# Attention passes: ScalarE copies expanded rows into the ring, POOL's gather adds to them, whole quads are fetched ahead

**Trace summary.** How to read it: one execution, slowest core, us unless ns; L and a number is a source line. 1 busy time by engine, 2 the same in 40 slices (tenths; PEclk the granted TensorE clock), 3 DMA queues, 4 the chain that set the end, 5 groups by cost and what they waited for, 6 DMA issues and landing times. The chain is left out here.

```text
span 6722.3 us, 93000 instructions
## 1 busy us (share of the span) xinstructions
PE 5003.9 (74%) x29088; PEld 3397.1 (51%) x29088; DVE 3109.3 (46%) x7293; ACT 1696.5 (25%) x4273; POOL 2528.0 (38%) x2524
## 2 busy tenths in 40 slices
PE   3555776888887777777898999999999977333333
PEld 2334555777775666666444444444444434333333
DVE  5888996777775666665664212111121123111111
ACT  3007994444443333333101001011010021000000
POOL 0780004666654777776000000000000003777776
PEclk7658998999999999999899999999999987555555
DMA  3458997555543444444673553544535514111112
GB/s 117 153 163 279 326 327 210 144 145 145 145 128 101 124 125 123 126 122 105 227 261 135 193 191 133 195 162 162 195 130 193 195 48 178 49 50 50 49 49 55
DMA packets 460316, 1009.73 MB, mean 150 GB/s; under 512 B 66081, under 2 KB 309718, under 8 KB 449494
## 3 DMA queue, kind: packets, MB, share of 16 engines
q1 hardware_dynamic: 348454, 711.13, 31.4%
q0 software_dynamic: 111536, 293.76, 15.3%
HBM read 768.42 MB, written 236.21 MB: 149 GB/s over the span
## 5 line engine op out<-in xcount | busy, mean ns | idle before, releaser
L1863 POOL DMA_INDIRECT ring<-rows,stage x1428 | 1423.8, 997 | 1203.4 <-ACT stage L1912 607.1
L1718 POOL DMA_INDIRECT ring<-rows,stage x808 | 826.0, 1022 | 2713.4 <-ACT stage L1702 2467.5
L1365 PE MATMUL ps<-strip,trans_part 128*128 128x512 f16 (+1 forms) x8232 | 1606.5, 356 | 23.3 <-DVE trans_part L1282 23.3
L1937 PE MATMUL ps<-here,spread 128*128 x3264 | 940.4, 411 | 456.4 <-DVE ring L1895 423.0
L1365 PEld LDWEIGHTS ps<-strip,trans_part 128*128 128x128 bf16 x8232 | 756.5, 98 | 928.2 <-issue 77.4
L1769 PE MATMUL ps<-ring,mark 128*128 128x128 f32 x1616 | 414.7, 438 | 646.2 <-DMA ring<-rows,stage 645.0
L1937 PEld LDWEIGHTS ps<-here,spread 128*128 128x128 f32 x3264 | 564.9, 193 | 573.2 <-issue 527.8
L1895 DVE TENSOR_TENSOR ring<-ring,ps 128x512 f32<-128x512 f32 x816 | 560.8, 687 | 588.2 <-PE ps L1937 394.7
L1769 PEld LDWEIGHTS ps<-ring,mark 128*128 128x128 f32 x1616 | 357.1, 326 | 703.8 <-issue 703.8
L1955 PE MATMUL ps<-ring,mark 128*128 128x128 f32 x3264 | 686.3, 298 | 0.0
L1274 DVE TENSOR_TENSOR trans<-ps,be 128x512 f32<-128x512 f32 x96 | 66.4, 692 | 1186.7 <-PE ps L1355 1186.7
(11 more groups left out here) (339 smaller groups left out, 5369.0 us busy)
## 6 DMA issues: line engine op xcount, KB each, us to landing
strip<-adj SPq DMA_DIRECT2D x392, 800.0 KB, 4.3
adj<-piece SPq DMA_DIRECT2D x120, 640.0 KB, 4.0
locs<-loc_rows SPq DMA_DIRECT2D x420, 128.0 KB, 3.1
ahead<-ahead_piece SPq DMA_DIRECT2D x125, 320.0 KB, 4.1
back<-back_piece SPq DMA_DIRECT2D x125, 320.0 KB, 4.5
sheet<-ahead SPq DMA_DIRECT2D x25, 1600.0 KB
sheet<-back SPq DMA_DIRECT2D x25, 1600.0 KB
ring<-rows,stage POOLq DMA_INDIRECT x2236, 2.5
```

The source lines that it names most:

```text
L1365: last = eng.matmul(k.ps[:, b, 0:cols], part[:, (step * NW + w) % TABLES, m, t * D:(t + 1) * D], strip[:, at % RING, c0:c0 + cols], start= ...
L1718: eng.indirect_dma_start(ring[:, t, :], None, rows, bass.IndirectOffsetOnAxis(stage[:, t:t + 1], 0)).then_inc(s_full[q], 16)
L1863: eng.indirect_dma_start(ring[:, t, :], None, rows, bass.IndirectOffsetOnAxis(stage[:, t:t + 1], 0)).then_inc(s_full[q], 16)
L1937: last = eng.matmul(hid[:, j, :], spread[:, q, t * P:(t + 1) * P], here[:, bass.ds(cols[t] * 2, W2)], start=True, stop=True)
```

**Timings so far.**

| | us |
|---|---|
| median of 3 runs | 6737.03 (6726.92 to 6743.44) |
| profiled execution | 6724.05, span 6722.3 |
| PE / PEld busy | 5003.9 / 3397.1 |
| DVE / ACT / POOL busy | 3109.3 / 1696.5 / 2528.0 |
| first attention pass, its POOL gathers start | 1056.5 |
| second attention pass, its last scatter starts | 3178.8 |

**Reference program.**

```python
edge_feat = concatenate([h[src], h[dst]], axis=-1)
messages = relu(edge_feat @ msg_W1 + msg_b1) @ msg_W2 + msg_b2
att = sigmoid(relu(edge_feat @ att_W1 + att_b1) @ att_W2 + att_b2)
aggregated = segment_sum(messages * att, dst)
h = _mlp2(concatenate([h, aggregated]), upd_W1, upd_b1, upd_W2, upd_b2) + h + global_repr
```

**Patch.** ScalarE, no longer VectorE, empties `hid`: it copies a pair of expanded tiles into their places in `ring`, four quads ahead (LAG 4 in place of 2). POOL's gather comes after the copy and adds the source rows to it (`compute_op=ALU.add`). VectorE only makes the dots, for all four tiles of a quad in a row. In the first pass the rows fetched early are no longer one tile of each quad but all four tiles of every fourth quad (51 quads); those quads have no gather, and VectorE adds `hid` to them as before. ScalarE's order in a turn is: copy of pair 0 of quad g+4, the index words of quad g+6, sigmoid and four Relus of quad g, copy of pair 1 of quad g+4. TensorE loads a quad's addresses in the middle of an earlier turn, once, into one of six sets of registers. A loop body has 12 turns in place of 6.

```diff
-                tile = (i * QUAD + t) * QUAD
+                tile = i * QUAD * QUAD + t
...
-    def __init__(self, k, eng, table):
-        self.k, self.eng, self.table = k, eng, table
-        self.regs = [eng.alloc_register(f"where_{k.uid()}") for _ in range(2 * QUAD)]
+    def __init__(self, k, eng, table, quads=1):
+        self.eng, self.table = eng, table
+        while len(k.where_regs) < quads:
+            k.where_regs.append([eng.alloc_register(f"where_{k.uid()}") for _ in range(2 * QUAD)])
+        self.sets = k.where_regs[:quads]
 
     def load(self, quad):
 
-        self.eng.load(self.regs, self.table[0:1, bass.ds(quad, 1), :].rearrange("p g j -> p (g j)"))
-        col = [self.eng.snap(r, min_val=0, max_val=(NW - 1) * P) for r in self.regs[:QUAD]]
-        scalar = [self.eng.snap(r, min_val=COL, max_val=COL + 2 * NW - 2) for r in self.regs[QUAD:]]
+        regs = self.sets[quad % len(self.sets)]
+        self.eng.load(regs, self.table[0:1, bass.ds(quad, 1), :].rearrange("p g j -> p (g j)"))
...
-    NQ = 6
-    LAG = 2
-    in_body, bodies = QUAD * NQ, NT // (QUAD * NQ)
+    NQ, LAG, TURNS = 6, 4, 12
+    QUADS = NT // QUAD
+    bodies = QUADS // TURNS
...
+    ahead = lambda turn: early is not None and turn % QUAD == 0
+    gathers = lambda turn, slot: sum(not ahead(t) for t in range(turn + 1) if t % NQ == slot % NQ)
+    staged = lambda turn: sum(not ahead(t) for t in range(turn + 1))
+
+    def landed(i, turn):
+
+        return i * (16 * QUAD * gathers(TURNS - 1, turn)) + 16 * QUAD * gathers(turn, turn)
...
+            def refill(i, turn):
+                quad = early[bass.ds(i * TURNS + turn, QUAD), :, :]
+                eng.dma_start(ring[:, turn % NQ * QUAD:(turn % NQ + 1) * QUAD, :], quad.rearrange("t p c -> p t c"))\
+                   .then_inc(s_early[turn % NQ], 16)
...
+            def gather(i, turn, _):
+                if ahead(turn):
+                    return
+                eng.wait_ge(s_staged, i * staged(TURNS - 1) + staged(turn))
+                for pair in range(2):
+
+                    eng.wait_ge(s_add, i * (2 * TURNS) + (2 * turn + pair + 2))
                     eng.sem_inc(s_go, 1)
-                    for j in gathered:
-                        t = q * QUAD + j
-                        eng.indirect_dma_start(ring[:, t, :], None, rows,
-                                               bass.IndirectOffsetOnAxis(stage[:, t:t + 1], 0)).then_inc(s_full[q], 16)
+                    for t in range(turn % NQ * QUAD + 2 * pair, turn % NQ * QUAD + 2 * pair + 2):
+                        eng.indirect_dma_start(ring[:, t, :], None, rows, bass.IndirectOffsetOnAxis(stage[:, t:t + 1], 0),
+                                               compute_op=ALU.add).then_inc(s_full[turn % NQ], 16)
...
-                    for pair in range(2):
-                        t = q * QUAD + pair * 2
-
-                        eng.wait_ge(s_exp, g * 2 + (pair + 1 + NQ * 2))
-                        eng.tensor_tensor(ring[:, t:t + 2, :], ring[:, t:t + 2, :], hid, ALU.add).then_inc(s_add, 1)
-                        for j in (pair * 2, pair * 2 + 1):
-
-                            eng.wait_ge(s_add, g * 2 + (j // 2 + 2))
-                            t = q * QUAD + j
-                            eng.scalar_tensor_tensor(ring[:, t, D:W2], ring[:, t, D:W2], 0.0, w_att[:, :], ALU.max, ALU.mult,
-                                                     accum_out=dot[:, t:t + 1]).then_inc(s_dot, 1)
...
+            def sum_of(i, turn, pair):
+
+                eng.wait_ge(s_early[turn % NQ], i * 16 + 16 * (turn // TURNS + 1))
+                eng.wait_ge(s_exp, i * (2 * TURNS) + (2 * turn + pair + 1 + 2 * NQ))
+                eng.tensor_tensor(pair_of(turn, pair), pair_of(turn, pair), hid, ALU.add).then_inc(s_add, 1)
+
+            def body(i, turn, done):
+                summed = ahead(turn + LAG) and not done
+                if summed:
+                    sum_of(i, turn + LAG, 0)
+                if ahead(turn):
+                    eng.wait_ge(s_add, i * (2 * TURNS) + (2 * turn + 3))
+                else:
+                    eng.wait_ge(s_full[turn % NQ], landed(i, turn))
+                for j in range(QUAD):
+                    t = turn % NQ * QUAD + j
+                    eng.scalar_tensor_tensor(ring[:, t, D:W2], ring[:, t, D:W2], 0.0, w_att[:, :], ALU.max, ALU.mult,
+                                             accum_out=dot[:, t:t + 1]).then_inc(s_dot, 1)
+                if not done and not (turn + LAG + 1 >= TURNS and i is last):
+                    spread_quad(i, turn + LAG + 1)
+                if not (turn + 1 >= TURNS and i is last):
+                    mark_quad(i, turn + 1)
+                if summed:
+                    sum_of(i, turn + LAG, 1)
...
+            def copy(i, turn, pair):
+
+                eng.wait_ge(s_done, i * TURNS + (turn + 1))
+                eng.wait_ge(s_exp, i * (2 * TURNS) + (2 * turn + pair + 1 + 2 * NQ))
+                eng.activation(pair_of(turn, pair), hid, ACT.Copy).then_inc(s_add, 1)
+
+            def index(i, turn):
+
+                q = turn % NQ
+                eng.activation(stage[:, q * QUAD:(q + 1) * QUAD], words[:, bass.ds((i * TURNS + turn) * QUAD, QUAD), D_SRC],
+                               ACT.Copy).then_inc(s_staged, 1)
+
+            def body(i, turn, done):
+                q = turn % NQ
+                copied = not done and not ahead(turn + LAG)
+                if copied:
+                    copy(i, turn + LAG, 0)
+                if not ahead(turn):
+                    eng.wait_ge(s_full[q], landed(i, turn))
+                if not ahead(turn + NQ):
+                    index(i, turn + NQ)
+                eng.wait_ge(s_dot, i * (TURNS * QUAD) + (turn + 1) * QUAD)
+                eng.activation(att[:, q * QUAD:(q + 1) * QUAD, 0], dot[:, q * QUAD:(q + 1) * QUAD], ACT.Sigmoid,
+                               bias=b_att[:, 0:1]).then_inc(s_att, 1)
+                eng.wait_ge(s_att, i * TURNS + (turn + 1))
+                for j in range(QUAD):
+                    t = q * QUAD + j
+
+                    eng.activation(ring[:, t, 0:D], ring[:, t, 0:D], ACT.Relu, scale=att[:, t, 0:1]).then_inc(s_msg, 1)
+                if copied:
+                    copy(i, turn + LAG, 1)
...
+            def quad(g):
+                more = g + LAG < QUADS
+                now, scalar = found[g]
+                if more:
+                    eng.wait_ge(s_spread, g + (LAG + 1))
+                for j in range(QUAD):
+                    if more and j % 2 == 0:
+                        expand(g + LAG, j // 2)
+                    if j == 0:
+                        eng.wait_ge(s_mark, g + 1)
+                    if j == 2 and g + LAG + 1 < QUADS:
+
+                        found[g + LAG + 1] = tiles.load(g + LAG + 1)
+                    eng.wait_ge(s_msg, g * QUAD + (j + 1))
+                    eng.matmul(k.psf[:, bass.ds(now[j], D)], mark[:, g % NQ, j, :], ring[:, g % NQ * QUAD + j, 0:D],
+                               start=False, stop=False, skip_group_check=True)
+                    done = eng.matmul(k.psf[:, bass.ds(scalar[j], 2)], mark[:, g % NQ, j, :], att[:, g % NQ * QUAD + j, :],
+                                      start=False, stop=False, skip_group_check=True)
+                done.then_inc(s_done, 1)
```

More of the change, by code:

```diff
@@ L66, in __init__ @@
         self.sems, self.used = {}, {}
+        self.where_regs = []
     def sb(self, name, shape, dt=F32, ctx=None):
@@ L1437 @@
 class Where:
-    def __init__(self, k, eng, table):
-        self.k, self.eng, self.table = k, eng, table
-        self.regs = [eng.alloc_register(f"where_{k.uid()}") for _ in range(2 * QUAD)]
+    def __init__(self, k, eng, table, quads=1):
[3 more added lines that the diff above has]
+        self.sets = k.where_regs[:quads]
     def load(self, quad):
-        self.eng.load(self.regs, self.table[0:1, bass.ds(quad, 1), :].rearrange("p g j -> p (g j)"))
-        col = [self.eng.snap(r, min_val=0, max_val=(NW - 1) * P) for r in self.regs[:QUAD]]
-        scalar = [self.eng.snap(r, min_val=COL, max_val=COL + 2 * NW - 2) for r in self.regs[QUAD:]]
+        regs = self.sets[quad % len(self.sets)]
+        self.eng.load(regs, self.table[0:1, bass.ds(quad, 1), :].rearrange("p g j -> p (g j)"))
+        col = [self.eng.snap(r, min_val=0, max_val=(NW - 1) * P) for r in regs[:QUAD]]
+        scalar = [self.eng.snap(r, min_val=COL, max_val=COL + 2 * NW - 2) for r in regs[QUAD:]]
         return col, scalar
@@ L1815, in attention_pass, with every, pair_of @@
     s_here, s_back = k.sem("s_here"), k.sem("s_back")
-    gathered = range(QUAD) if early is None else range(1, QUAD)
-    landed = 16 * len(gathered)
     words = k.by_dst
-    index = lambda t0, n: words[:, bass.ds(t0, n), D_SRC]
     hid = k.ps[:, 7, :].rearrange("p (s c) -> p s c", s=2)
+    ahead = lambda turn: early is not None and turn % QUAD == 0
[3 more added lines that the diff above has]
```

(100 more changed lines are left out.)

**Estimate beforehand.** The prediction took a cycle of TensorE and ScalarE, about 5.65 us per quad, to bound both passes: 224 + 48 us in the first and 67 in the second, some 340 slower, 7,080 us, range 6,920 to 7,300.

**Outcome.** The kernel now needs 13.9% more time.

The changed kernel takes 7,666.29 us (7,660.61 to 7,684.53) against 6,734.02 us for the kernel before (now eight runs): a ratio of 1.1385, 95% interval 1.1372 to 1.1397, 932 us slower. Its profiled execution has a span of 7,671.0 us.

What follows compares the result with a forecast made beforehand.

Steps and rivals of the forecast that it cites:

- the chain of ScalarE and TensorE: Second pass: a quad was to take the 5.65 us cycle in place of POOL's 5.32, 67 us slower over 204 quads.
- an adding gather might cost POOL more: POOL's gather: an accumulating one that costs POOL more would add to the some 340 us; no size given.
- the in-order chain: Both passes: quad g's scatter waits for a Relu behind the copy for quad g+4; about 5.65 us per quad.
- its TensorE terms: In the 5.65 us cycle: one expansion at 1.13 us and three blocks of TensorE at 0.98 each.
- 224 + 48 + 67: Microseconds added: first pass cycle 224, its 51 whole quads 48, second pass cycle 67; some 340 slower in sum.
- The whole quads fetched ahead: First pass, 51 quads: four dots of 0.29 us replace the index in the cycle, about 0.95 more each, 48 us.
- The way to a faster kernel that was named: ScalarE hides behind TensorE: first pass towards 3.91 us per quad, 130 us less, second on POOL; about 6,605 us; faster 0.10.

**Why the prediction was wrong.**

The direction was right and the size was not: forecast were 7,080 us with 7,300 as the upper end, measured 7,666 us. The main causes are two, one for each pass: the second is held by POOL's gather, which the addition made dearer (441 us), and the first by a chain of TensorE and ScalarE, which the lower clock of TensorE made longer (479 us). Together they are 920 of the 932 us.

**The second pass, 441 us: the adding gather.** A gather takes POOL 1.57 us on the mean where a storing one took 1.03, and with the 0.30 us between two of them four make 7.48 us per quad in place of 5.32. The prediction read rightly that POOL already had no pause there, and then priced the pass by the chain of ScalarE and TensorE alone, 204 x (5.65 - 5.32) = 67 us. That an adding gather might cost POOL more stood as a remark, outside the sum. The step that failed is that one: on the one engine that bounds the stage, the changed instruction was carried at the price of the old one. Three runs show the cause. The old kernel, with its gather made to add and a memset for it, took 7,401 us. The changed kernel with ScalarE's and VectorE's order mended took 7,420 us and kept 7.48 us per quad in this pass, and so did the changed kernel with its clock there raised from 0.72 to 0.89 by extra matmuls: neither the order nor the clock holds it.

**The first pass, 479 us: the in-order chain, in part at TensorE's lower clock.** The chain was forecast link by link: the scatter of a quad waits for a Relu that stands in ScalarE's queue behind the copy of what TensorE has just expanded. It is there, with the copy at 0.597 us (forecast about 0.6) and a wait of TensorE of about 1.59 us per quad (forecast 1.58 for copy, index, sigmoid, Relu and hand-overs). The failed step is the size of its TensorE terms: an expansion and three blocks were priced at 1.13 and 0.98 each, as read in a stretch whose granted clock was 1.00. In the changed kernel the granted clock of this pass is 0.81: after some of the waits part of the blocks run at the lower of the two levels, 1.2 GHz. Quads start 5.62 us apart while the blocks are at the full clock and up to 8.12 apart where they are not. With the gather storing again and the chain left in place this pass kept 6.90 us per quad, so the gather does not hold it. In that kernel's second pass the four blocks of a quad were 0.91, 1.21, 1.56 and 1.75 us, 1.48 more than at the full clock, and it still took 7,615 us. With matmuls of zeros put into TensorE's wait, the clock of both passes was 1.00 and the same kernel was 339 us above the kernel before; the forecast sum for the chain, 224 + 48 + 67, was "some 340". The parts agree too: at the full clock the first pass took 5.88 us per quad, 204 x (5.88 - 4.55) = 271 us against 224 + 48 forecast. So the chain was sized rightly for a TensorE at 2.4 GHz; the clock that it did not keep is the other 204 x (6.90 - 5.88) = 208 us of this pass.

The Trainium skill, "TensorE: Matmul & The Clock Gate", section "HAM oscillation — how this bites in real kernels", describes a matmul loop that waits for a transfer in every tile and starts each tile cold. The runs agree with it in that a wait in every turn lowers the clock, here one on ScalarE in place of a transfer: with the gather storing, the granted clock of the second pass was 0.76 with a wait of 1.59 us per quad and 1.00 with the wait filled. They differ from it in where the slow part starts: in the quad of 0.91, 1.21, 1.56 and 1.75 us the scatter right behind the wait still ran at the full clock, and the blocks grew from the next expansion on.

**Why the two do not add.** Each pass is held by the slower of two cycles: in the second POOL's 7.48 us hide the chain's 7.0 (measured with the gather storing); in the first the chain's 6.90 hide POOL's 5.64. Hence taking away one cause alone gives back little or only one pass: 51 us with the storing gather, 246 us with the mended order. With both gone, in a kernel that leaves the destination rows out, it took 6,712 us, 0.9977 of before.

**The other points.** The whole quads fetched ahead were forecast at 48 us, 0.95 in each of 51, because VectorE's dots stand in their chain. TensorE's wait in these quads was 2.62 us in place of 1.59, 51 x 1.03 = 53 us; the lower clock that follows the longer wait was not in the forecast. The way to a faster kernel that was named, TensorE's own 3.91 per quad in the first pass and POOL's 5.32 in the second, about 6,605 us, was not reached by taking away both causes: the second pass fell to 5.11, but the first stopped at 4.48, and by what was not settled.

**What to carry to other kernels.**

Before work is moved into another engine's in-order queue, follow one turn through the queues of both sides: if an instruction that the other engine needs at once stands behind one that needs that engine's newest result, the two engines take turns. Here TensorE's wait was paid twice in the first pass, once as idle time and once as a lower clock afterwards (208 us), so a price read at the full clock should be checked against the waits that the change adds. And where one engine has no pauses in a stage, the first question is what the change does to the price of its own instruction: the addition left VectorE's rows and came back in POOL's, 1.57 us a gather in place of 1.03.

**What the runs showed of the hardware.**

An adding gather of 128 rows of 1 KB takes POOL 1.545 us (median over both passes; 1.536 at least) against 0.946 (0.940 at least) for one that stores. The medians of all eight traces of this case, four with adding and four with storing gathers, lie within 0.002 us of these, though the clock and the order of the work differ. The means in a window are higher, above all that of the storing gather in the second pass of the kernel before, 1.03; what lengthens some of them was not tried. The Trainium skill, "DMA: Bandwidth & Descriptors", section "SWDGE vs HWDGE vs iDMA", says that accumulating during a DMA is possible only in DMAs issued from GpSimd, those whose descriptors software makes; no run here issued one from another engine. The transfers grow too. The queue that carries the gathers in 600 us of the second pass (packets, MB, share of 16 engines), before with 451 gathers:

```profile
q0 software_dynamic: 21600, 59.01, 34.5%
```

and in the changed kernel with 321:

```profile
q0 software_dynamic: 46077, 41.96, 50.7%
```

That is 48 packets a gather before and 144 now, for the same 0.131 MB, and 0.46 us of all 16 engines (0.345 x 600 / 451) against 0.95. These engines were busy for 0.57 of that window, so they had idle time left. Whether POOL's extra 0.6 us go into the descriptors of those packets was not tried.

Matmuls of zeros count as work for the clock: three of them in each turn, in 1.46 us, took the granted clock from 0.76 to 1.00 (the second pass, storing gather).
